# Recommender with history attention: path chosen earlier in the sort, no dummy matmuls before the first spread, first quarter's cats loaded apart, users' product behind the first product

### What does this kernel compute?

```python
u = user_table[uid]
cur = concat([mat_table[mid], cat_table[cat]], 1)                    # 512 x 128
hist = concat([mat_table[historical_mid], cat_table[historical_cat]], 2)   # 512 x 200 x 128
comb = concat([cur_e, hist, cur_e - hist, cur_e * hist], 2)
h = sigmoid(sigmoid(comb @ lau_w1 + lau_b1) @ lau_w2 + lau_b2)       # 256, then 128
aw = (h @ lau_w3 + lau_b3)[..., 0]
scores = softmax(where(mask == 1, aw, NEG)) * maskf
lau, hmean = sum_t(scores * hist), sum_t(maskf * hist) / sum(maskf)
x = bn(concat([u, cur, lau, hmean]))
x = leaky_relu(bn(x @ mlp_w1 + mlp_b1)); x = leaky_relu(bn(x @ mlp_w2 + mlp_b2))
return x @ mlp_w3 + mlp_b3                                           # 512 x 2
```

### What does the change do?

The maximum is reduced and read by VectorE after half of shift 4, not after shifts 4 and 5, and VectorE reads it into its register at once. The sorted path drops its eight dummy matmuls. The transposes of the permutation and ScalarE's copies of them, and the users' product and its copy, move from ahead of the loop into its first quarters; so does one VectorE reduction (`stack`). The first load of category rows is split: the first quarter's part, with a semaphore of its own, then the rest.

```diff
@@ spread_loop (sync queue): load
+                first = 0
+                if plan.halves == 1 and t.n == 0:
+                    first = t.made().stop
+                    sp.dma_start(cat_rows[:, t.load, :, 0:first],
+                                 rows[:, :, 0:first].broadcast_to([KP, G, first])).then_inc(cats_first, 16)
+                if plan.halves == 1 and t.n == 1:
+                    sp.wait_ge(cats_loaded[0], 16)
+                sp.dma_start(cat_rows[:, t.load, :, first:made],
+                             rows[:, :, first:made].broadcast_to([KP, G, made - first]))\
                   .then_inc(cats_loaded[t.load], 16)
@@ tensor_loop: then
+                if t == 0:
+                    pe.wait_ge(user_gathered, 16 * C)
+                    pe.wait_ge(levels_ready, 1)
+                    for c in range(C):
+                        last = pe.matmul(ps_pool[0:E, :], user_tok[:, c, :], perm[:, c, :],
+                                         start=(c == 0), stop=(c == C - 1))
+                    last.then_inc(user_flipped, 1)
+                if 1 <= t <= 4:
+                    wait(pe, perm_taken, t - 1)
+                    for c in range(C):
+                        last = pe.transpose(ps_slots[:, c * P:(c + 1) * P], perm[:, c, (t - 1) * P:t * P], ident[:, :])
+                    last.then_inc(perm_turned, 1)
+                if t == 7:
+                    pe.wait_ge(perm_taken, 4)
@@ flip_own
-            pe.wait_ge(perm_taken, 4)
...
-            (the users' product, as above)
@@ TensorE ahead of the branch
-            (the 16 transposes of perm into ps_z1)
@@ TensorE, sorted path
-                pe.wait_ge(perm_taken, 4)
-                pe.wait_ge(biases_ready, 3)
-                hold(pe, ps_z2, 8)
+                pe.wait_ge(perm_first, 1)
                 pe.wait_ge(tok_ready, 1)
@@ scalar_loop: then (from take_own and from ahead of the branch)
+                if t == 0:
+                    act.wait_ge(user_flipped, 1)
+                    act.wait_ge(vec, 1)
+                    act.activation(user_t[0:E, :], ps_pool[0:E, :], ACT.Copy).then_inc(user_ready, 1)
+                if 2 <= t <= 5:
+                    act.wait_ge(perm_turned, t - 1)
+                    act.activation(perm_t[:, t - 2, :], ps_slots[:, :], ACT.Copy).then_inc(perm_taken, 1)
@@ vector_loop: tick
-                    wait(dve, cats_loaded[t.load], 16 * (t.load_turn + 1))
+                    if plan.halves == 1 and t.q == 0:
+                        dve.wait_ge(cats_first, 16)
+                    else:
+                        wait(dve, cats_loaded[t.load], 16 * (t.load_turn + 1))
@@ vector_loop: then
+                if t == 3:
+                    (stack reduction, from ahead of the branch)
@@ VectorE ahead of the branch
-            for bit in range(4, 6):
-                shift_group(dve, chain, 0, bit)
+            shift_group(dve, chain, 0, 4, (0,))
             dve.wait_ge(most_flipped, 1)
             chain(dve.tensor_reduce(most[:, :], ps_soft[0:1, 0:P], AX.X, ALU.max))
             dve.sem_inc(most_ready, 1)
-            for bit in range(6, BITS):
+            most_tokens = dve.value_load(most[0:1, 0:1], min_val=0, max_val=T + P)
+            shift_group(dve, chain, 0, 4, (1,))
+            for bit in range(5, BITS):
                 shift_group(dve, chain, 0, bit)
             end_group(dve, chain, 0)
...
-            with dve.If(dve.value_load(most[0:1, 0:1], min_val=0, max_val=T + P) > P):
+            with dve.If(most_tokens > P):
```

More of the change, by code:

```diff
@@ L339, in rec_kernel @@
         gathered = [[sem(f"gathered{r}_{a}") for a in range(4)] for r in range(RINGS)]
+        cats_first = sem("cats_first")
         cats_loaded = [sem(f"cats_loaded{k}") for k in range(LOADS)]
@@ L436, in load @@
                 rows = cat_slots[turn].rearrange("(g s) x -> s g x", g=G)[bass.ds(t.column, 1), :, 0:made]
-                sp.dma_start(cat_rows[:, t.load, :, 0:made], rows.broadcast_to([KP, G, made]))\
+                first = 0
[7 more added lines that the diff above has]
+                             rows[:, :, first:made].broadcast_to([KP, G, made - first]))\
                   .then_inc(cats_loaded[t.load], 16)
@@ L745, in flip_own @@
                 last.then_inc(shared_done, 1)
[L746 to L750, removed]
         @block.tensor
@@ L777, in _ @@
             pe.transpose(ps_soft[0:1, 0:P], excess[:, :], ident[:, :]).then_inc(most_flipped, 1)
[L780 to L786, removed]
             pe.wait_ge(most_ready, 1)
@@ L877, in take_own @@
             act.wait_ge(setup_done, M1)
-            act.wait_ge(user_flipped, 1)
-            act.wait_ge(vec, 1)
-            act.activation(user_t[0:E, :], ps_pool[0:E, :], ACT.Copy).then_inc(user_ready, 1)
         def take_cats(act, plan, turn, bank):
@@ L1032, in _ @@
             act.activation(count_level[:, 0:S], ps_pool[:, 0:S], ACT.Copy, scale=BIG).then_inc(levels_ready, 1)
-            for a in range(4):
-                act.wait_ge(perm_turned, a + 1)
-                act.activation(perm_t[:, a, :], ps_z1[a // 2][a % 2][:, :], ACT.Copy).then_inc(perm_taken, 1)
             act.wait_ge(biases_ready, 3)
@@ L1268, in then @@
                     level_slots(dve, group_chain, 0 if plan.halves == 1 else 2)
+                if t == 3:
+                    group_chain(dve.tensor_reduce(stack[:, :], ident[:, :].rearrange("p (g i) -> p i g", i=W),
+                                                  AX.X, ALU.add), True)
                 if plan.halves == 2:
@@ L1384, in _ @@
             dve.sem_inc(most_ready, 1)
-            for bit in range(6, BITS):
+            most_tokens = dve.value_load(most[0:1, 0:1], min_val=0, max_val=T + P)
+            shift_group(dve, chain, 0, 4, (1,))
+            for bit in range(5, BITS):
                 shift_group(dve, chain, 0, bit)
             end_group(dve, chain, 0)
-            chain(dve.tensor_reduce(stack[:, :], ident[:, :].rearrange("p (g i) -> p i g", i=W), AX.X, ALU.add), True)
-            with dve.If(dve.value_load(most[0:1, 0:1], min_val=0, max_val=T + P) > P):
+            with dve.If(most_tokens > P):
                 vector_loop(dve, GENERAL)
```

### What does the profiler show before the change?

One profiled execution on the slowest core, in us unless ns is written; L12 is line 12 of the kernel. 1 busy time (PEld: TensorE's weight loads), 2 busy tenths in 40 slices (PEclk: granted clock), 3 DMA queues, 4 the chain that ended last, 5 costly groups with the idle time before them and its releaser, 6 DMA issues.

```text
span 831.4 us, 20577 instructions
## 1 busy us (share of the span) xinstructions
PE 791.6 (95%) x7321; PEld 622.7 (75%) x7324; DVE 631.4 (76%) x2164; ACT 446.8 (54%) x1475; POOL 584.1 (70%) x666
## 2 busy tenths in 40 slices
PE   3678999999999999999999999999999999999998
PEld 2456777788788788888888788788788788787733
DVE  6589999866787777777787787777777787777545
ACT  5236555535555655555555555655555556656512
POOL 6477777777777777777777777777777777777300
PEclk9899999999999999999999999999999999999999
DMA  7233333333542333223333323333633333232100
GB/s 182 27 43 39 39 38 38 40 32 41 35 45 40 40 39 37 37 37 39 39 41 39 40 41 40 40 40 30 41 37 40 41 39 41 39 41 28 17 1 1
DMA packets 43930, 32.90 MB, mean 40 GB/s; under 512 B 15917, under 2 KB 33453, under 8 KB 43821
## 3 DMA queue, kind: packets, MB, share of 16 engines
q0 software_dynamic: 19072, 19.57, 25.9%
q1 hardware_dynamic: 24605, 11.53, 5.9%
q10 hardware_dynamic: 144, 0.41, 0.1%
HBM read 31.33 MB, written 0.14 MB: 38 GB/s over the span
## 4 chain that ended last, share of the span: by engine, by line
POOL 67%; issue 22%; PE 7%; ACT 2%; DVE 1%; DMA 1%; POOLq 0%; SPq 0%; DVEq 0%
POOL hist L498 67%; PE ps_z L599 2%; PE ps_z L688 1%; PE ps_z L640 1%; PE ps_z L606 1%; DMA tok_raw<-in_r_historical_cat 1%; DMA hist<-in_L_rec_mat_table,idx_ring 0%; PE ps_z L836 0%; PE ps_z L784 0%; PE ps_hist L701 0%; ACT mask_term L1004 0%; ACT perm L1028 0%; PE ps_soft L762 0%; ACT weights L1025 0%; DVE bn_raw L1065 0%
## 5 line engine op out<-in xcount | busy, mean ns | idle before, releaser
L498 POOL DMA_INDIRECT hist<-in_L_rec_mat_table,idx_ring x416 | 403.5, 970 | 137.0 <-issue 126.5
L917 ACT ACTIVATE t<-ps_z,z_bias 128x102 f32<-128x102 f32 (+12 forms) x1024 | 258.4, 364 | 195.2 <-PE ps_z L640 195.2
L640 PE MATMUL ps_z<-hist_t,w_row 128*128 128x102 f32 (+12 forms) x2048 | 251.5, 276 | 2.0 <-issue 2.0
L640 PEld LDWEIGHTS ps_z<-hist_t,w_row 128*128 128x128 f32 x2048 | 239.6, 192 | 3.4 <-issue 2.9
L1213 DVE TENSOR_SCALAR one_hot<-cat_rows,cat_id 125x256 bf16<-125x256 f16 (+1 forms) x1024 | 214.5, 300 | 5.4 <-DMA cat_rows<-cat_slots 5.4
L1242 DVE SCALAR_TENSOR_TENSOR w_row<-w_raw,cur_t,ps_z 128x256 f32<-128x256 f32 x512 | 210.8, 472 | 0.0
L688 PE MATMUL ps_z<-t,w_sb 128*128 128x403 f32 (+3 forms) x512 | 203.4, 520 | 0.0
L701 PEld LDWEIGHTS ps_hist<-cat_part,one_hot 125*128 125x128 bf16 x1984 | 168.5, 99 | 45.7 <-issue 38.7
L498 POOL DMA_INDIRECT hist<-in_L_rec_cat_table,idx_ring x168 | 160.3, 954 | 51.2 <-issue 51.2
L701 PE MATMUL ps_hist<-cat_part,one_hot 125*128 125x192 bf16 x1984 | 185.8, 246 | 4.2 <-ACT hist_t L928 3.0
L1188 DVE TENSOR_REDUCE hist<-ps_hist 128x128 f32<-128x384 f32 (+1 forms) x128 | 69.6, 544 | 112.7 <-PE ps_hist L701 112.3
(11 more groups left out here) (174 smaller groups left out, 369.1 us busy)
## 6 DMA issues: line engine op xcount, KB each, us to landing
cat_rows<-cat_slots SPq DMA_DIRECT2D x32, 250.0 KB
hist<-in_L_rec_mat_table,idx_ring POOLq DMA_INDIRECT x416, 3.4
hist<-in_L_rec_cat_table,idx_ring POOLq DMA_INDIRECT x168, 3.0
mw<-in_L_rec_mlp_w SPq DMA_DIRECT2D x1, 768.0 KB
w_raw<-in_L_rec_lau_w SPq DMA_DIRECT2D x1, 512.0 KB, 5.6
mw<-in_L_rec_mlp_w SPq DMA_DIRECT2D x1, 512.0 KB
tok_raw<-in_r_mask ACTq DMA_DIRECT2D x1, 400.0 KB, 3.2
tok_raw<-in_r_historical_mid SPq DMA_DIRECT2D x1, 400.0 KB, 4.1
```

Source lines behind the costliest of these rows:

```text
L498: pool.indirect_dma_start(dst, None, table[:, :], bass.IndirectOffsetOnAxis(idx, axis=0)).then_inc(done, 16)
L640: last = pe.matmul(ps_z1[0][m][:, at:at + width], w_row[:, z.two, g, m * P:(m + 1) * P], hist_t[:, z.pair, g, first:first + width], start= ...
L917: last = act.activation(t1[:, z.two, m, at:at + width], ps_z1[0][m][:, at:at + width], ACT.Tanh, scale=0.5, bias=z1_bias[:, m, bass.ds(z.r ...
```

### How long did it take before?

| | |
|---|---|
| median of 3 runs | 834.5 us (833.52 to 834.9) |
| profiled execution: its time / its span | 833.2 us / 831.4 us |
| busy TensorE / VectorE / GpSimd / ScalarE | 95% / 76% / 70% / 54% |
| indirect gathers of the loop | 416 + 168, mean 970 and 954 ns |
| lowest granted TensorE clock in a 40th of the span | 8 tenths, second slice (20.8 to 41.6 us) |
| chain that ended last, by engine | POOL 67%, issue 22%, PE 7% |

### Did it help?

About level: a run takes 0.44% less time than it did.

The changed kernel takes 830.29 us (median of five runs, 829.45 to 831.28) against 834.5 us (833.52 to 834.9); the ratio is 0.9956 with a 95% interval of 0.9944 to 0.9967, which is 3.7 us, between 2.8 and 4.7 us. The medians are 4.2 us apart, which lies in that interval.

What follows compares the result with a forecast made beforehand. GpSimd's unbroken gathers were taken to bound the kernel: the spread starting 3.5 us sooner, less its colder run (2.36 to 3.2 us), leaves 2.7 us, the other moves little or zero; forecast 831.8 us, between 830.0 and 834.0 us.

Steps and rivals of the forecast that it cites:

- the gathers set the end: Loop: GpSimd waits for nothing but its own issue from its first gather at 38.12 us, which hangs on the first spread.
- the end moves one for one with the first gather: Kernel end: an earlier first gather brings it forward equally; TensorE's loop may come up to 1.3 us less early.
- the tokens become the limit: Setup: without dummies TensorE's branch ends before 28 us, the spread waits for tokens, starting near 30.1 us, 3.5 us sooner.
- VectorE's read: Middle of the sort: reading the count into a register delays the tokens, taken as 1 to 2 us of 4.65 us.
- the colder spread: First spread: without dummies it meets a colder TensorE, 2.36 us may become 3.2 us, leaving 2.7 us of gain.
- 8 tenths: Profile slice at the spread: the figure cited for the colder TensorE that the spread meets without dummies.
- the cats and the early start of the loop: Loop start: the split load brings VectorE and TensorE forward, but gathers still end the loop; users' product and transposes count zero.
- 6 us less wait for the first one-hot: Loop start: the first one-hot waited until 45.24 us for its load of cats, and 6 us of that may go.
- the gathers hold TensorE only in the last units: Last tiles: their rows come so late that TensorE stands 1.28 us for one of them before 771.95 us.

### Why was the prediction right?

The main cause of the 3.7 us (ratio 0.9956) is that GpSimd, which gathers without a pause from its first gather to its last, began sooner: at 35.47 us against 38.12 us in the traces, which is 3.38 us sooner when allowance is made for the 0.73 us by which the setup of the changed kernel's profiled run was late before the change acts. When five idle GpSimd instructions (3.07 us) were put ahead of the first gather of the changed kernel, all else kept, the ratio went back to 0.9990 (0.9978 to 1.0002), though the first one-hot stayed more than 5 us ahead of where it was before the change.

- That the gathers set the end and that their first one hangs on the first spread: right. With the gathers early and the cats and users as in the old kernel, the ratio was again 0.9956 (0.9941 to 0.9972). That the end moves one for one with the first gather holds within the noise: 3.38 us there and 3.7 us (2.8 to 4.7) at the end for the change, 2.32 us and 1.75 us (1.0 to 2.5) with the dummies alone out.
- That the dummies go and the tokens become the limit: right. The spread starts 0.14 us after the tokens' last cast ends (30.59 to 30.73 us), 3.59 us sooner counted from the same point of the setup; 3.5 us were forecast. That they agree to 0.1 us is luck, since another execution with the same code up to the spread started it 0.66 us sooner still. With the dummies taken out alone the spread started nearly as early (3.41 us), then held up by TensorE's branch and not by the tokens, and the kernel gained 1.75 us.
- VectorE's read, taken as 1 to 2 us: right, 1.05 us of standing inside the sort. It could not be saved by reading later: with the read back at the branch the spread started 1.14 us sooner, and VectorE then stood 3.56 us before it could transpose what the spread had made, so that the first gather came only 0.30 us sooner and the kernel took 831.4 us.
- The mis-sized term is the colder spread. It was taken as 0.84 us (2.36 to 3.2 us) lost on the way to the gather. It took 3.00 us, 0.64 us more, and of these only 0.21 us reached the gather: 3.59 less 0.21 are the 3.38 us, where the forecast had 2.7. The dummies had warmed TensorE for the second half of the spread alone. With them the granted clock was 0.50 as well until 35.14 us, 1.55 us into the spread, and ScalarE could start on its first half 1.68 us after the spread's start in both kernels. Only the second of VectorE's two transposes came later. The "8 tenths" that the forecast took for an engine without dummies are the mean of a slice in which the dummies ran.
- That the cats and the early start of the loop add nothing: right. Alone they gave 1.0002 (0.9989 to 1.0014); with them taken out of the changed kernel the ratio stayed at 0.9956. Counting 6 us less wait for the first one-hot was too much: it came 4.60 us sooner counted from the same point of the setup, and 1.25 us when only the load was split and the users' product moved.
- That the gathers hold TensorE only in the last units missed other places. At quarter 29 (unit 7) TensorE stood 1.67 us for a gather in the changed kernel, 1.41 us with the dummies out alone and 1.81 us with only the cats split and the users' product moved. In these three runs that quarter's transposes began 193.85, 193.90 and 193.69 us after the first gather: the gathers set TensorE's place there too. The landing isn't that fixed in every run, as in the kernel before TensorE passed there 192.76 us after the first gather without a wait. With the gathers held back by idle instructions it stood 1.40 and 1.98 us at quarters 1 and 3. In the profiled run of the changed kernel TensorE lost its lead of 3.3 us at quarter 29, by the wait and by a granted clock of 0.50 behind it, and gained only at the end, where the old waits of 0.41 and 1.28 us are gone. So this pair of profiles is 1.9 us apart and the medians 4.2 us; through which of these places the other executions gain isn't shown.

### What carries over to other kernels?

Where one engine issues without a pause from its first instruction to its last, and another is as fast as it within a few us, look for what the first instruction of that queue waits for; work moved for the other engine shows in early rows and is taken back at the next place where the two meet. The chain of waits can name either engine: here it passed from 67% GpSimd to 71% TensorE, while the cause stayed the gathers' start. Filler matmuls put ahead of a product to keep TensorE warm delay it as soon as its data is ready before they end: here taking eight of them out, and nothing else, brought the first gather 2.32 us forward, while the colder spread behind a free start cost it 0.21 us. A profile of one execution can be luckier or less lucky than the kernel by as much as such a change is worth.

### What did the runs show of the hardware?

Around unit 7 the gathers land far behind their issue. The last gather of quarter 29 was issued by 212.9 us in the kernel after and TensorE could go on at 229.32 us, some 16 us later; the DMA share was 0.63 between 220 and 240 us at 39 GB/s, against 0.31 at 37 GB/s in the next 20 us. Why the same bytes keep the queues busy twice as long there was not tried.

After the wait of 1.67 us a group of matmuls took 3.01 us instead of 1.58 us, with a granted clock of 0.50 from 229.70 to 233.11 us. After the wait of 1.81 us, in the kernel before with only the cats split and the users' product moved, the same group took 1.58 us. So a wait of this size may or may not cost clock as well.

The spread ran 3.00 us after 8.25 us of idleness and 2.36 us behind the dummies. The Trainium skill, page "TensorE: Matmul & The Clock Gate", section "What's actually happening", says that the throttled state is the default and that activity releases it. The kernel before agrees, with a granted clock of 0.50 from 30 to 34 us, while the dummies ran, 0.71 from 34 to 36 us and 1.00 from there on. In the kernel after the trace has no record of the clock before 35.14 us, and its windows show 1.00 up to there for want of one, so in that case the durations and not the granted clock tell it.

Three GpSimd instructions of the setup, an iota and two products, go along with slower VectorE instructions beside them. In the sort of the kernel after:

```profile
26.32 0.59 POOL L592 IOTA pooled_t<- 128x512 f32 x1
26.49 1.97 DVE L1152 COPY_PREDICATED key<-moving,key 128x136 int32<-128x136 int32 x1
26.89 0.71 POOL L596 TENSOR_TENSOR w_cur<-w_raw 128x256 f32<-128x256 f32 x1
27.57 0.71 POOL L597 TENSOR_TENSOR exps<-w_raw 128x256 f32<-128x256 f32 x1
```

The same copy took 0.33 us in the kernel before, where the three GpSimd instructions ran from 25.51 to 27.57 us and three later VectorE instructions took 0.82, 0.65 and 0.65 us; the same three took 0.31, 0.26 and 0.24 us in the kernel after, where GpSimd was done by then. So the tokens, on which the spread now waits, come about 1.6 us later than the sort alone would give them, an estimate from these rows; no run moves the GpSimd instructions away, so that they are the cause isn't shown.
